# A result stored in rows of 512 bytes, and two of ScalarE's copies moved in its order

## The diff under test

Three things change. The output in device memory becomes 128 x 2 x 128 float32: each half of the result lies in a row of 512 bytes for each partition, of which 66 numbers (264 bytes) are the result and the rest zeros, which GpSimd sets at the start; the host cuts them off. `under_last` moves ahead of the two query exponentials. The fourth key block moves behind the four value blocks.

```diff
@@ buffers
+        fin_rows = place("fin_rows", [P, 2, ROW])        # ROW = 128
-        fin = place("fin", [P, KT, TQ])
@@ SyncE
             for h in range(2):
-                o = slice(h * KT // 2, (h + 1) * KT // 2)
+                sp.wait_ge(S["pad_set"], 1)
                 sp.wait_ge(S["fin_set"], h + 1)
-                sp.dma_start(out[:, o, :], fin[:, o, :]).then_inc(S["stored"], 16)
+                sp.dma_start(out[:, h, :], fin_rows[:, h, :]).then_inc(S["stored"], 16)
@@ ScalarE
             act.activation(ek[:, :, :], ek[:, :, :], ACT.Exp).then_inc(S["ek_exp"], 1)
+            halfwords = cen_parts[:, :, :, :].bitcast(BF16)
+            act.activation(under_last[:, :, :, :], halfwords[:, :, :, 2 * TQ - 1].unsqueeze(2).to_broadcast([P, PARTS, HPT, KT]),
+                           ACT.Copy).then_inc(S["under_set"], 1)
             act.wait_ge(S["eq_sub"], 1)
             act.activation(q_tr[:, 0:KT, :], q_tr[:, 0:KT, :], ACT.Exp, scale=rstd_col[:, 0:1]).then_inc(S["eq_exp"], 1)
             act.activation(q_tr[:, TAIL, :], q_tr[:, TAIL, :], ACT.Exp, scale=rstd_row[:, TQ - 1:TQ]).then_inc(S["eq_exp"], 1)
-            halfwords = cen_parts[:, :, :, :].bitcast(BF16)
-            act.activation(under_last[:, :, :, :], ...)
             act.wait_ge(S["ek_exp"], 1)
             act.wait_ge(S["rows_zero"], 2)
-            for j in range(HPT):
+            def key_block(j):
                 act.activation(k_t[0:HD, :, j, :], ek[HD * j:HD * (j + 1), :, :].rearrange("p m t -> p t m"),
                                ACT.Copy).then_inc(S["k_rows"], 1)
+
+            for j in range(HPT - 1):
+                key_block(j)
             act.wait_ge(S["proj_v"], 1)
             for j in range(HPT):
                 act.activation(v_t[0:HD, :, j, :], ...).then_inc(S["v_rows_t"], 1)
+            key_block(HPT - 1)
             act.wait_ge(S["vt_mm"], 1)
@@ VectorE: the same three operations for each half, in fin_rows
+            fin = [fin_rows[:, h, 0:KT // 2 * TQ].rearrange("p (m t) -> p m t", t=TQ) for h in range(2)]
@@ GpSimd
             pool.memset(avg[:, :], 1.0 / D).then_inc(S["avg_set"], 1)
+            pool.memset(fin_rows[:, :, :], 0.0)
             pool.memset(cen0[:, :, TQ:TP], 0.0).then_inc(S["zero_set"], 1)
@@ host
-    out = nc.dram_tensor("out", [P, KT, TQ], F32, kind="ExternalOutput").ap()
+    out = nc.dram_tensor("out", [P, 2, ROW], F32, kind="ExternalOutput").ap()
```

More of the change, by code:

```diff
@@ L47 @@
 NG = TQ // TG
+ROW = 512 // 4
 G_BANKS = (2, 3, 7, 0)
@@ L830, in _ @@
             act.activation(q_tr[:, TAIL, :], q_tr[:, TAIL, :], ACT.Exp, scale=rstd_row[:, TQ - 1:TQ]).then_inc(S["eq_exp"], 1)
-            halfwords = cen_parts[:, :, :, :].bitcast(BF16)
-            act.activation(under_last[:, :, :, :], halfwords[:, :, :, 2 * TQ - 1].unsqueeze(2).to_broadcast([P, PARTS, HPT, KT]),
-                           ACT.Copy).then_inc(S["under_set"], 1)
             act.wait_ge(S["ek_exp"], 1)
             act.wait_ge(S["rows_zero"], 2)
-            for j in range(HPT):
+            def key_block(j):
                 act.activation(k_t[0:HD, :, j, :], ek[HD * j:HD * (j + 1), :, :].rearrange("p m t -> p t m"),
                                ACT.Copy).then_inc(S["k_rows"], 1)
+            for j in range(HPT - 1):
+                key_block(j)
             act.wait_ge(S["proj_v"], 1)
@@ L1281, in _ @@
             dve.tensor_reduce(mixed[:, 1, :, :], sum_of_parts(3), AX_X, ALU.add).then_inc(S["r_mixed"], 1)
+            fin = [fin_rows[:, h, 0:KT // 2 * TQ].rearrange("p (m t) -> p m t", t=TQ) for h in range(2)]
             def mixed_channels(h):
                 dve.wait_ge(S["f_mm"], h + 1)
-                return mark(dve.tensor_reduce(fin[:, halves[h], :], sum_of_parts(4 + 2 * h)[:, halves[h], :, :], AX_X, ALU.add))
+                return mark(dve.tensor_reduce(fin[h], sum_of_parts(4 + 2 * h)[:, halves[h], :, :], AX_X, ALU.add))
             def gated(h, whole):
@@ L1288, in gated @@
                 dve.wait_ge(S["gate_set"], 1)
-                return mark(dve.tensor_tensor(fin[:, halves[h], :], fin[:, halves[h], :], gate[:, halves[h], :], ALU.mult))
+                return mark(dve.tensor_tensor(fin[h], fin[h], gate[:, halves[h], :], ALU.mult))
             def third_residual(h, product):
@@ L1293, in third_residual @@
                 dve.wait_ge(S["x2_whole"], 1)
-                dve.tensor_tensor(fin[:, halves[h], :], fin[:, halves[h], :], x2[:, halves[h], :], ALU.add).then_inc(S["fin_set"], 1)
+                dve.tensor_tensor(fin[h], fin[h], x2[:, halves[h], :], ALU.add).then_inc(S["fin_set"], 1)
             product = gated(0, mixed_channels(0))
@@ L1414 @@
         b, i = divmod(c, CPB)
-        y[b, starts[i] + own[i]:starts[i] + TQ] = r.results[c]["out"].transpose(2, 1, 0).reshape(TQ, D)[own[i]:]
+        y[b, starts[i] + own[i]:starts[i] + TQ] = r.results[c]["out"][:, :, 0:KT // 2 * TQ].reshape(P, KT, TQ).transpose(2, 1, 0).reshape(TQ, D)[own[i]:]
     return y
```

## The computation

```python
# cross attention: 128 queries, 2048 keys
x = x + softmax(q(LN(x)) @ k(ctx).T / sqrt(32)) @ v(ctx) @ Wo + bo
# linear attention, within each token, over its 16 heads
h = LN(x); Q, K, V = h @ W_Q.T, h @ W_K.T, h @ W_V.T
sK = softmax(K over the 32 channels of a head)
tran_V = einsum('bldh,blhe->blde', sK, V)
x = x + einsum('blhd,blde->blhe', softmax(Q over the head), tran_V)
# feed forward: mu_r, mu_k mix each token with the one before it
h = LN(x)
r = sigmoid(mix(h, mu_r) @ W_r.T); k = mix(h, mu_k) @ W_k.T
x = x + r * (square(relu(k)) @ W_v.T)
```

## The kernel as it stood

| what | value |
|---|---|
| median of 3 runs | 150.24 us (149.88 to 150.75) |
| the profiled execution's own time | 149.6 us |
| span of its slowest core, core 6 | 147.7 us |
| spans of all cores | 145.9 to 147.7 us |
| granted TensorE clock, mean by core | 0.993 to 1.000 |
| busy: PE, DVE, ACT, POOL | 95%, 79%, 58%, 11% |
| the chain that ended last, share by engine | PE 77%, DMA 7%, DVE 4%, SP queue 3%, ACT 3% |
| issue of the two stores of the result | 143.9 and 144.3 us |
| packets of the two stores | 256, of 264 bytes each |
| SyncE's last wait, for the stores | 2.6 us |

### Its profile

One profiled execution on the slowest core, in us unless ns is written; L12 is line 12 of the kernel. 1 busy time (PEld: TensorE's weight loads), 2 busy tenths in 40 slices (PEclk: granted clock), 3 DMA queues, 4 the chain that ended last, 5 costly groups with the idle time before them and its releaser, 6 DMA issues.

```text
span 147.7 us, 3095 instructions; the slowest of 8 cores (145.9 to 147.7 us)
## 1 busy us (share of the span) xinstructions
PE 140.2 (95%) x1268; PEld 136.9 (93%) x1269; DVE 116.0 (79%) x220; ACT 85.3 (58%) x144; POOL 15.9 (11%) x34
## 2 busy tenths in 40 slices
PE   7999999999999999999999999999999889989980
PEld 7989999999999999999999999999999789956970
DVE  0467195988799999796699999999989759869870
ACT  4176437876686588712776682616662449866400
POOL 4200000000000000050000020299000100210000
PEclk9999999999999999999999999999999999999997
DMA  4999999998000000059999300351707000000000
GB/s 75 251 297 339 344 317 339 333 339 286 4 7 0 0 0 4 0 140 308 262 308 315 162 0 4 93 191 20 268 18 266 0 2 4 0 0 4 0 4 18
DMA packets 4477, 19.67 MB, mean 133 GB/s; under 512 B 752, under 2 KB 1008, under 8 KB 2544
## 3 DMA queue, kind: packets, MB, share of 16 engines
q1 hardware_dynamic: 4464, 19.48, 41.9%
HBM read 19.41 MB, written 0.07 MB: 132 GB/s over the span
## 4 chain that ended last, share of the span: by engine, by line
PE 77%; DMA 7%; DVE 4%; SPq 3%; ACT 3%; issue 2%; DVEq 0%
PE ps L457 10%; PE ps L451 10%; PE ps L452 10%; PE ps L417 9%; PE ps L421 9%; PE ps L413 9%; DMA ct_raw<-in_ctx_t 7%; PE ps L351 3%; PE ps L495 3%; PE ps L339 3%; PE ps L534 2%; PE ps L363 1%; SPq L273 1%; PE ps L388 1%; ACT k_t L838 1%
## 5 line engine op out<-in xcount | busy, mean ns | idle before, releaser
L451 PE MATMUL ps<-p_hi,cr_hi 128*128 128x264 f32 x120 | 31.0, 289 | 0.0
L452 PE MATMUL ps<-p_hi,cr_lo 128*128 128x264 f32 x120 | 30.4, 284 | 0.0
L452 PEld LDWEIGHTS ps<-p_hi,cr_lo 128*128 128x128 f32 x120 | 22.6, 189 | 0.0
L451 PEld LDWEIGHTS ps<-p_hi,cr_hi 128*128 128x128 f32 x120 | 22.6, 188 | 0.0
L413 PE MATMUL ps<-qp_hi,ct_hi 128*128 128x264 f32 x128 | 21.6, 289 | 0.0
L417 PE MATMUL ps<-qp_hi,ct_lo 128*128 128x264 f32 x128 | 21.1, 285 | 0.1
L421 PE MATMUL ps<-qp_lo,ct_hi 128*128 128x264 f32 x128 | 20.8, 284 | 0.0
L457 PE MATMUL ps<-p_lo,cr_hi 128*128 128x264 f32 x120 | 19.5, 285 | 0.0
L722 ACT ACTIVATE sc<-ps 128x264 f32<-128x264 f32 x32 | 12.4, 390 | 11.9 <-PE ps L421 11.1
L417 PEld LDWEIGHTS ps<-qp_hi,ct_lo 128*128 128x128 f32 x128 | 17.7, 188 | 0.3 <-DVE ct_lo L932 0.3
L413 PEld LDWEIGHTS ps<-qp_hi,ct_hi 128*128 128x128 f32 x128 | 17.8, 188 | 0.1
(11 more groups left out here) (216 smaller groups left out, 239.9 us busy)
## 6 DMA issues: line engine op xcount, KB each, us to landing
cr_raw<-in_ctx_r SPq DMA_DIRECT2D x4, 1024.0 KB, 22.7
ct_raw<-in_ctx_t SPq DMA_DIRECT2D x3, 1024.0 KB, 14.8
wq_sb<-in_wq SPq DMA_DIRECT2D x4, 256.0 KB, 6.4
wkt_sb<-in_wkt SPq DMA_DIRECT2D x4, 256.0 KB, 8.2
w_q_sb<-in_w_q SPq DMA_DIRECT2D x1, 1024.0 KB, 6.2
w_k_sb<-in_w_k SPq DMA_DIRECT2D x1, 1024.0 KB, 9.7
wv_sb<-in_wv SPq DMA_DIRECT2D x1, 1024.0 KB, 13.8
wo_sb<-in_wo SPq DMA_DIRECT2D x1, 1024.0 KB, 15.9
```

What stands on the lines that cost most here:

```text
L451: pe.matmul(o, cr_hi[:, t, d], hi, start=t == 0, stop=False)
L452: pe.matmul(o, cr_lo[:, t, d], hi, start=False, stop=False)
```

## Timing with the edit

New time over old: 0.9886, so faster.

With the change the kernel took 148.47 us (median of 6 runs; five lie between 148.29 and 148.53, and one of 153.06 us, in which core 6 alone was 5 us longer, is left out of the ratio) beside 150.16 us before (149.43 to 150.75). The ratio is 0.9886, with an interval of 0.9854 to 0.9918: 1.69 us less where 0.75 us was forecast, and under the low end of the range, 148.7 us. The profiled execution took 148.44 us (149.6 before), its longest span is 146.7 us on core 7 (147.7 before, on core 6), and the spans of all cores lie between 146.0 and 146.7 us where they lay between 145.9 and 147.7.

What follows compares the result with a forecast made beforehand. ScalarE was taken to set the pace around 130 us, with only the stores running at the end. ScalarE's order 0.35 us plus stores 0.4 us made 0.75 us, so 149.5 us, range 148.7 to 150.2.

Steps and rivals of the forecast that it cites:

- What bounds the stretch near 130 us: Around 130 us, before the product of keys and queries: ScalarE sets the pace, and TensorE idles 0.51 us for the fourth value block.
- what the two moves on ScalarE give: ScalarE, 127 to 131 us: under_last and the fourth key block moved, product starts earlier; gain 0.35 us, not the full 0.6.
- GpSimd's fill costs nothing: Kernel start: GpSimd's fill lies in its 1.39 us of idle time before the input arrives and costs nothing.
- The store, taken as 0.4 us: Kernel end: landings of 2.1 and 3.1 us after issue; 512-byte rows were taken to save 0.4 us of the extra 1.0.
- partial rows beside each other, or the queue: Second store's extra 1.0 us: if from adjacent partial rows, most of it goes; if from the queue, nothing does.
- The other side: Final stores: 33 KB more per store lands the last 1.5 us later, 151.2 us; slower by over 0.5% got 0.07.

## Afterwards

### Why the prediction was half the gain

The main cause of the measured outcome is the store. With the stores alone changed the kernel took 149.26 us against 150.78 on the same chip (ratio 0.9895, interval 0.9867 to 0.9922); with ScalarE's two moves alone it took 150.56 (0.9985, 0.9963 to 1.0008). The whole change measured 0.9886, 0.9892 and 0.9905 in three comparisons. An earlier comparison on another chip, where the kernel before took 149.24 us, did not part the two: 148.64 us with the stores alone (0.9947), 148.78 with the moves alone (0.9963).

- **What bounds the stretch near 130 us, and what the two moves on ScalarE give: right.** The prediction let the small copy vanish in ScalarE's wait, let the value blocks begin when the value projection ends, and let the fourth key block become the new last wait ahead of the product, for a gain of 0.35 us and not 0.6. After the change the value blocks waited 0.24 us for the projection, the product came 4.48 us behind the key exponential where it had been 4.77 (core 6), and VectorE's last result 17.34 us behind it on most cores where it had been 17.65. That is 0.31 us, on the path of every core. The forecast took 0.35 because it let the product begin before the change where the record of the transposes ends, at 131.44 us; it began at 131.37. As a time it is 0.2 us with the order alone on one chip, inside the noise, and 0.3 to 0.8 us by the interval on another.
- **GpSimd's fill costs nothing: right.** It took 0.32 us out of the idle time before the input, and the operation behind the wait for the input started at 2.71 us where it had started at 2.73.
- **The store, taken as 0.4 us: wrong, and it is the term that missed.** It should have been about 1.2 us. The prediction read one core alone, where one store landed in 2.1 us and the other in 3.1, took 2.1 as what a store costs in any case, and gave half of the 1.0 us between them. Both numbers were late landings. On two other cores of the same trace the longest landing was 1.6 us, and on all eight it ran from 1.6 to 3.1. After the change all eight lie at 1.6 to 1.7. On core 6 the store's part is thus about 1.2 us (3.45 us from the last result to the end became 2.22), not 0.4; with the stores alone changed the time fell by 1.5 us on one chip and by 0.6 to 0.8 on another.
- **The metric was left out.** The time is that of the slowest core, so where landings vary by 1.5 us from core to core, as in the profile before, a late one is likely to be on the path: there the slowest core, core 6, was the one with the longest landing. Within that profile alone the gain can be followed: core 6 ended at 147.7 us on its late store; with every core's lateness gone, core 0 would have been last, whose result was ready at 144.86 us. Take 0.31 us off for the order and add 2.06 to 2.22 us for a store on time: 146.6 to 146.8 us, and the measured span after is 146.7. The profiled executions differ by 1.16 us (149.6 and 148.44); the medians differ by 1.69, since the profiled execution before was 0.6 us faster than its kernel's median. No trace shows which landings the slower runs had.
- **The mechanism "partial rows beside each other, or the queue": neither as put.** Rows of 264 bytes set 512 bytes apart, so that the two stores write no common row, landed up to 2.5 us after issue and took the gain away (ratio 1.0012, beside 0.9947 for the stores alone in full rows in the same comparison). Rows of 512 bytes set 528 bytes apart landed up to 2.6 us after issue and took it away as well (0.9999). Rows of 320 bytes set 512 bytes apart landed in at most 1.7 us and kept all of it (0.9894, against 0.9892 for the full change in the same comparison). SyncE issued the two stores 0.4 to 0.5 us apart in every variant, late or on time, so its queue is not what makes them late. A length of 512 bytes is not what counts, and for the end of a row it is shown that its place does: 320 is a multiple of 64 and on time, 264 is not and late, with the same beginnings and the same distance, though in two comparisons. That the beginning of a row must lie on such a multiple too is the simplest reading of the rows at 528 bytes, which begin at multiples of 16, but they also run over boundaries of 512 bytes, and no run separates the two. Whether the block is 32 or 64 bytes wasn't tried. That the memory reads a block and merges it when a row covers it in part is an explanation that fits, not one that a trace shows. The Trainium skill ("Collectives: The Full Stack", section "Rules for kernel authors") gives a 32-byte alignment of the buffers of a collective as what prevents a read, modify and write; the landings here (264 bytes up to 2.5 us, 320 bytes at most 1.7 us) are consistent with it for a plain store, and do not tell 32 from 64.
- **The other side, more bytes making the last landing 1.5 us later, for 151.2 us: did not happen.** The bytes of the stores nearly doubled, from 33.0 to 64.0 KB each (31 KB more, not the 33 that the prediction named), and the packets were still over in about 1 us. The price was not worked out either: 1.5 us on top of 150.24 would be 151.7, and no row gave the 1.5.

Two things stay open. The gain of the stores differs from sitting to sitting (a sitting is a set of runs side by side on one chip), and so does the kernel before, which took 149.24 us in one sitting and 150.79 in the next on the same chip: 0.8 us by the ratio where the kernel before took 149.24 us, 1.5 where it took 150.78; the one profile of the old stores in the latter sitting (ScalarE's moves alone) had landings up to 3.4 us, and the one in the former up to 2.3, which points to the landings but is one execution each. And with rows of 264 bytes at 512, or of 512 at 528, the kernel took 149.2 to 149.3 us although ScalarE's faster order was in it, 0.45 to 0.5 us more than the old stores with that same order in the same sitting (148.78). In the profiles six of eight cores landed later than 1.8 us with either of these rows, and two with the old stores, which fits the times, but it is one execution of each, and no run says why rows with wider gaps should land late on more cores.

### What to carry to other kernels

When a store's landing ends the program, read it on every core and take the longest, not only on the slowest core: here one trace of the kernel before held both 1.6 and 3.1 us, and the difference was what there was to gain. If the landings of one store differ that much from core to core, see where its rows begin and end in device memory before thinking of bytes or of issue; filling a row up to a multiple of 64 bytes, at an aligned distance, cost no time here. When a long instruction is moved from ahead of one wait to behind it, write down both new last waits, as here the value projection and the key block itself: that gave the 0.31 us out of the 0.6 that were moved.

### What the runs showed that was not expected

- The late part of a landing lies behind the last packet: 1.9 us with no packet moving in the kernel before, on core 6, against 0.3 us after the change on core 7, and at most 0.5 us on any core after it.
- Rows of 512 bytes that begin at multiples of 16 bytes were as late (2.6 us) as short ones of 264 bytes (2.5 us), and short rows of 320 bytes on multiples of 64 were on time (at most 1.7 us).
- The changed kernel's own median moved from 148.47 to 149.14 and 149.47 us between sittings with the stores on time on all cores in each profile. In the profile of the last, the final result of core 3 came at 146.06 us where the other seven had theirs between 144.03 and 145.07, so what varies there lies ahead of the tail. On core 3 the trace shows it at the start: TensorE waited 2.0 us for the first of the weights `wkt_sb` to land and began at 10.74 us what it began at 8.36 to 9.29 on the other seven. What delayed that load, and whether it sets the medians of the other runs, is not shown.

```profile
10.74 2.04 PE L389 MATMUL ps<-q_blk,wkt_sb 128*128 128x132 f32 x16 [2.01 <-DMA wkt_sb<-in_wkt]
```
